# Cross-attention on one Trainium2 core: ScalarE, in place of VectorE, forms the bias of the exponentials

## The chip, the core and the metric

The kernel runs on one core of a Trainium2 chip. A core has TensorE (PE: matmuls, and the weight loads PEld beside them), VectorE (DVE), ScalarE (ACT), GpSimd (POOL) and SyncE (SP), which here only issues DMAs. The engines run their own instruction streams and wait for each other by semaphores. The metric is the device time of one execution in microseconds (us).

## The reference, cut to what matters

`x` is 2 x 2048 x 640, `ctx` 2 x 158 x 1024; 20 heads of 32 columns. The last four rows of `ctx` are the "ip" tokens.

```python
q = heads(x @ W_q)
probs_t = softmax(q @ heads(text @ W_k).T * scale)          # over 154 text tokens
text_out = probs_t @ heads(text @ W_v)
fused = q @ heads(ip @ W_k_ip).T * scale + 0.5 * cos(probs_t @ text, ip)
ip_out = (softmax(fused) * mask) @ heads(ip @ W_v_ip)
out = x + (text_out + ip_out) @ W_out + b_out
```

The change touches the softmax over the text tokens: exp(c * s - c * max(s)), where s are the raw scores of one row in PSUM and c is the row's factor, since each row of x is scaled to unit length before the queries are formed and the factor is put back here.

## The kernel before

**Preparation.** The first 115 us or so measure and split the weights and build tables (up to `prepared`). Behind them come 32 tiles n of 128 rows. They run as pairs (u = 0 and 1), some of them written out and the middle ones in a hardware loop over pairs. Each tile has five groups g = 0..4 of four heads; i = 5n + g numbers the groups.

**Order by hand.** Every engine's stream is written out by hand per group. The scores of group i + 1 are started one group ahead. The streams of one group are:

- PE: wait for `e_ready` of group i, so for the exponentials; scores of group i + 1 (L1197, into two PSUM banks); transposes of e of group i (L1256); [g = 0: last fifth of the queries, L1185; g = 3: third pass of the second half of the output product]; the product of group i - 1 (L1240, L1247); transposes of the rest (L1263); then [g = 0: `transpose_out` of tile n - 2, L1209 and L1210; g = 1: first half of the output product, L1221 and L1223, which waits for `oT_lo`, the result of `out_low`; g = 2: two passes of the second half; g = 3: transpose of x, L1173; g = 4: 60 matmuls of the queries of tile n + 2, L1185].
- DVE: `maxima` of group i + 1 (L925, then L760); [g = 1: `out_low`, L1002; g = 4: `x_low`]; `e_low` of group i (L764); [g = 2, 3: `add_residual`, L1012]; `group_dots` of group i - 1 (L941, four pairs); [g = 1: `tail_a`, L956 to L962 and L759; g = 4: `tail_b`, `row_factors`, `tail_c`].
- ACT: [g = 4: `x_high`]; `e_high` of group i (L603, 128x512); `exps` of group i + 1: the four ip scores (L603, `row_ip`), then four exponentials (L709); `copy_rest` (128x256 f16); `copy_stats` of group i - 1 (128x148); [g = 0: `out_high` of tile n - 2 (L603, 128x768); g = 1: `row_squares`, L610; g = 4: `exp_ip`, L717].
- POOL: `split_rest` of group i (L501, L502, L505) as soon as `e_ready` comes; [g = 1: `residual`, L490; g = 2: `unit_rows` of tile n + 2 (L434, L439, L444) and `text_part` (L484); g = 3, 4: `norm_inverse`, L476].
- SP: among others the 16 DMAs that stack the queries of the next tile (L378), which the scores at g = 4 wait for.

**The lines of the change.** `maxima` takes the row maximum of four heads (L925) and then waits for that result itself, and forms `s_bias` = `s_max` * `row_c` * -1 with a TENSOR_SCALAR on 128x4 values (L760). `exps` on ACT waits for `max_ready` for the ip scores, and for `bias_ready` for the exponentials. `row_factors` forms `row_c` and `row_ip` of a tile two tiles ahead; `ts` and `copy` are the helpers in whose lines (L759, L760 and L603) these instructions are recorded.

Of the kernel before, what the change touches and what calls it, by code (L numbers as in the profile page):

```python
# [34 lines left out]
P = 128  # L35
# [16 lines left out]
def xattn_program(nc, x, ctx, mask, w_q, w_k, w_v, w_k_ip, w_v_ip, w_out, b_out, out):  # L52
# [9 lines left out]
    NG = HEADS // HG  # L62
# [21 lines left out]
    with ExitStack() as stack:  # L84
        def sb(name, shape, dt=F32):
            return stack.enter_context(nc.sbuf_tensor(name, shape, dt))

        def sem(name):
# [19 lines left out]

        t_rest = sb("t_rest", [P, 2, B, NPR, 2, WR], F16)
        x_in = sb("x_in", [P, 2, C])  # L110
        x_sq, x_sqg, x_rn, row_n, row_c, row_ip = (
            sb(n, [P, 2]) for n in ("x_sq", "x_sqg", "x_rn", "row_n", "row_c", "row_ip"))
        ip_pick = sb("ip_pick", [P, B * NIP])
        fac = sb("fac", [P, 32])
        mx = sb("mx", [P, 16])
# [6 lines left out]
        def part(rows, *dims, dt=F32):  # L122
# [74 lines left out]

        (R_CTX, R_WK, R_WKI, R_WV, R_WVI, R_WQ, R_WO, KF, KIF, VF, AF, GF, G2F, WQF, WOF, C1, C2,
         RHO, WVF, YM, GSC, R_WVJ, SCR0, SCR1, SCR2, N_WVJ) = range(26)  # L200
        (N_CTX, N_WK, N_WKI, N_WV, N_WVI, N_WQ, N_WO, M0) = range(8)

        def F(k):
            return fac[:, k:k + 1]
# [396 lines left out]
        def _(act):  # L601
# [93 lines left out]
                dst = stats[:, u, g * HG:(g + 1) * HG, :].rearrange("p (b h) w -> p b h w", b=2)  # L695
                copy(dst, src[:, :, :, 0:W_G]).then_inc(stats_ready, 1)

            def exps(i, par, g, u, queries_of=None):

                act.wait_ge(max_ready, i + 1)  # L700
                src = ps[:, BANK_B:BANK_B + 2, 0:2 * TA].rearrange("p b (h t) -> p b h t", h=2)
                copy(ip_score[:, u, g * HG:(g + 1) * HG, :].rearrange("p (b h) n -> p b h n", b=2),
                     src[:, :, :, T:TA], row_ip[:, u:u + 1]).then_inc(ip_ready, 1)
                act.wait_ge(bias_ready, i + 1)
                if not (known(i) and i < NG):
                    act.wait_ge(dots, i - NG + 1)
                for j in range(HG):
                    src = ps[:, BANK_B + j // 2, (j % 2) * TA:(j % 2) * TA + T]
                    last = nc.scalar.activation(e[:, g, j, :], src, ACT.Exp, bias=s_bias[:, par, j:j + 1],  # L709
                                                scale=row_c[:, u:u + 1])  # L710
                    if j == 0 and queries_of:
                        q_high(*queries_of, 1)
                last.then_inc(e_ready, 1)
# [9 lines left out]
                copy(oT[:, HI], ps_m[:, 0:C + P].rearrange("p (c s) -> p c s", c=CC + 1)  # L723
                     ).then_inc(oT_hi, 1)

            exps(0, 0, 0, 0)
            for n, u, _b, _f in tiles(act):
                for g in range(NG):
                    i = n * NG + g
                    par = (u * NG + g) % 2  # L730
                    if g == 0 and not before(n, 1) and not (known(n) and n + 1 >= NT):
                        q_high(n + 1, 1 - u, 0)
                    if g == 4 and loads_ahead(n):
                        x_high(n + 2)
                    e_high(i, par)
                    if not (known(i) and i == NT * NG - 1):
                        beside = g == 0 and not before(n, 1) and not (known(n) and n + 1 >= NT)
                        exps(i + 1, 1 - par, (g + 1) % NG, u if g < NG - 1 else 1 - u,
                             (n + 1, 1 - u) if beside else None)
                    copy_rest(i, par)  # L740
                    if not (known(i) and i < 1):
                        copy_stats(i - 1, (g - 1) % NG, u if g >= 1 else 1 - u)
                    if g == 0 and not before(n, 2):
                        out_high(n - 2)
                    if g == 1 and loads_ahead(n):
                        row_squares(n + 2, u)
                    if g == (3 if known(n) and n + 1 >= NT else 4) and not before(n, 1):
                        exp_ip(n - 1)
# [7 lines left out]
        def _(dve):  # L756
# [46 lines left out]
            def factors(kind):  # L803
                if kind == "kT":
                    magnitude(N_CTX, 0, None, R_CTX)
                    link(ts(F(AF), F(R_CTX), 2.0 ** 9))
                    link(ts(F(GF), F(R_CTX), F(R_CTX)))
                    link(ts(F(GSC), F(GF), EPS * EPS * 2.0 ** -10))
                    link(ts(F(GSC), F(GSC), 1e-37, op0=ALU.max))
                    link(ts(F(G2F), F(GF), 2.0 ** 5))  # L810
                    link(ts(F(GF), F(GF), 2.0 ** 4))
                    dve.wait_ge(ld_k_head, 16)
                    dve.wait_ge(ld_k, 16)
                    magnitude(N_WK, 1, w_stage[:, 0], R_WK)
                    link(ts(F(KF), F(R_WK), F(R_CTX)))
                    ts(F(KF), F(KF), SCALE * 2.0 ** 4).then_inc(fac_ready, 1)
                elif kind == "v":
                    dve.wait_ge(ld_v, 16)
                    magnitude(N_WV, 2, w_stage[:, 1], R_WV)
                    link(ts(F(VF), F(R_WV), F(R_CTX)))  # L820
                    ts(F(VF), F(VF), 2.0 ** 4).then_inc(fac_ready, 1)
                elif kind == "wq":
                    dve.wait_ge(ld_q, 16)
                    magnitude(N_WQ, 3, wq_sb, R_WQ)
                    ts(F(WQF), F(R_WQ), 2.0 ** 8).then_inc(fac_ready, 1)
                elif kind == "wo":
                    dve.wait_ge(ld_out, 16)
                    magnitude(N_WO, 4, wo_sb, R_WO)
                    ts(F(WOF), F(R_WO), 2.0 ** 8).then_inc(fac_ready, 1)
                elif kind == "kip":  # L830
                    dve.wait_ge(ld_kip, 16)
                    magnitude(N_WKI, 5, w_stage[:, 0], R_WKI)
                    link(ts(F(KIF), F(R_WKI), F(R_CTX)))
                    link(ts(F(KIF), F(KIF), SCALE * 2.0 ** 4))
                    link(ts(F(SCR0), N(N_WQ), N(N_CTX)))
                    link(ts(F(SCR0), F(SCR0), 2.0 ** -14))
                    link(ts(F(C1), F(SCR0), N(N_WK)))
                    ts(F(C2), F(SCR0), N(N_WKI)).then_inc(fac_ready, 1)
                elif kind == "wv":
                    dve.wait_ge(ld_vip, 16)  # L840
                    magnitude(N_WVI, 6, w_stage[:, 1], R_WVI)
                    link(nc.vector.tensor_tensor(F(N_WVJ), N(N_WVI), N(N_WV), ALU.max))
                    link(nc.vector.reciprocal(F(R_WVJ), F(N_WVJ)))
                    link(ts(F(RHO), N(N_WV), F(R_WVJ)))
                    link(ts(F(SCR0), F(R_WVJ), F(R_CTX)))
                    link(ts(F(SCR0), F(SCR0), 2.0 ** -2))
                    link(ts(F(SCR1), F(N_WVJ), N(N_CTX)))
                    link(ts(F(SCR1), F(SCR1), 2.0 ** -12))
                    link(ts(F(YM), F(SCR1), N(N_WO)))
                    ts(F(WVF), F(SCR0), F(R_WO)).then_inc(fac_ready, 1)  # L850

            def row_factors(n, u):

                dve.wait_ge(xrn_ready, n + 1)
                if not before(n, 2):
                    dve.wait_ge(e_ready, (n - 1) * NG)
                nc.vector.reciprocal(row_n[:, u:u + 1], x_rn[:, u:u + 1]).then_inc(rown_ready, 1)
                dve.wait_ge(rown_ready, n + 1)
                ts(row_c[:, u:u + 1], row_n[:, u:u + 1], F(C1)).then_inc(rowc_ready, 1)
                ts(row_ip[:, u:u + 1], row_n[:, u:u + 1], F(C2)).then_inc(rowc_ready, 1)  # L860

            def x_low(n):
# [55 lines left out]
                      ).then_inc(job_dve, 1)  # L918
            prepared(dve)

            def maxima(i, par, g, u):

                dve.wait_ge(scores, i + 1)
                src = ps[:, BANK_B:BANK_B + 2, 0:2 * TA].rearrange("p b (h t) -> p b h t", h=2)
                nc.vector.tensor_reduce(s_max[:, par, :].rearrange("p (b h) -> p b h", b=2),  # L925
                                        src[:, :, :, 0:T], axis=AX_X, op=ALU.max).then_inc(max_ready, 1)
                dve.wait_ge(max_ready, i + 1)

                ts(s_bias[:, par, :], s_max[:, par, :], row_c[:, u:u + 1], -1.0).then_inc(bias_ready, 1)

            def e_low(i, par):
                dve.wait_ge(eT_hi, i + 1)
# [81 lines left out]
                    in1=x_res[:, u, cols], op0=ALU.mult, op1=ALU.add).then_inc(y_ready[half], 1)  # L1014

            dve.wait_ge(pip_zero, 1)
            dve.wait_ge(rowc_ready, 4)
            maxima(0, 0, 0, 0)
            for n, u, b, _f in tiles(dve):
                for g in range(NG):  # L1020
                    i = n * NG + g
                    par = (u * NG + g) % 2
                    if not (known(i) and i == NT * NG - 1):
                        if g == NG - 1:
                            dve.wait_ge(rowc_ready, 2 * n + 4)
                        maxima(i + 1, 1 - par, (g + 1) % NG, u if g < NG - 1 else 1 - u)
                    if g == 0 and not before(n, 1) and not (known(n) and n + 1 >= NT):
                        q_low(n + 1, 0)
                    if g == 1 and not before(n, 2):
# [334 lines left out]
```

## Time and profile before

| | |
|---|---|
| median of 3 runs | 891.56 us (889.6 to 891.98) |
| span of the profiled execution | 890.8 us |
| busy PE / DVE / ACT / POOL | 773.2 / 756.5 / 585.0 / 474.6 us |
| the tiles, at one period each | about 120 to 890 us, 23.0 to 23.8 us a tile in the loop |
| PE waits for `out_low` (L1221 for L1002) | 44.8 us in 31 waits |
| L760 with `row_c`, 160 times | 99.3 us, from 229 to 1504 ns each |

The profile is of one execution. Its span, from the first to the last instruction, is 0.8 us under the median of the runs. Busy shares are averages; the chain of waits says which work set the end. A duration on DVE holds what the instruction waited for once it was under way, so one instruction with a wide spread of durations is worth a look.

### The profile page before, as it was taken

The numbers are of one execution on the slowest core, as the hardware profiler recorded it, in microseconds if no ns is written. First come the engines' busy times: TensorE is split into PE (matmuls) and PEld (weight loads), VectorE is DVE, ScalarE is ACT, GpSimd is POOL, SyncE is SP. The second block draws the span as 40 slices with busy tenths as digits, with TensorE's granted clock in tenths as the row PEclk, the third lists the DMA queues.
The fourth block names the chain that finished last, engine by engine and source line by source line (L and its number), as shares of the span: only waits on it lengthen the run. The fifth ranks groups of instructions, "written<-read, shape, count | busy, mean of one in ns | idle before, by whom it ended". The sixth has DMA issues, their size and how long they took to land.

```text
span 890.8 us, 25667 instructions
## 1 busy us (share of the span) xinstructions
PE 773.2 (87%) x8509; PEld 656.0 (74%) x8509; DVE 756.5 (85%) x2583; ACT 585.0 (66%) x1593; POOL 474.6 (53%) x734
## 2 busy tenths in 40 slices
PE   5996747899999999999999999999999999999785
PEld 3664547787877788878888887778787877788663
DVE  5538957999999999999999999999999999999872
ACT  1122858677777777777777777777777777777640
POOL 1211035565656666656666666656565656666552
PEclk9997969999999999999999999999999999999987
DMA  8473121222222222222222222222222222222100
GB/s 326 163 187 119 31 75 31 61 76 73 71 69 71 70 70 70 70 70 74 74 76 75 76 75 75 61 59 60 72 74 72 71 69 71 70 70 56 54 31 30
DMA packets 49892, 70.10 MB, mean 79 GB/s; under 512 B 15320, under 2 KB 31720, under 8 KB 49840
## 3 DMA queue, kind: packets, MB, share of 16 engines
q1 hardware_dynamic: 49840, 69.45, 26.2%
q8 instruction: 28, 0.46, 0.2%
q14 instruction: 24, 0.20, 0.1%
HBM read 36.41 MB, written 10.49 MB: 53 GB/s over the span
## 4 chain that ended last, share of the span: by engine, by line
PE 57%; DVE 17%; ACT 6%; issue 5%; SPq 1%; DMA 0%; POOL 0%; DVEq 0%; ACTq 0%; POOLq 0%
PE ps L1185 14%; PE ps L1221 11%; PE ps L1240 11%; DVE area L760 6%; PE ps L1197 6%; DVE area L925 6%; ACT area L709 5%; PE ps L1256 4%; DVE area L1002 3%; PE ps L1209 2%; PE ps L1247 2%; PE ps L1223 2%; PE ps L1173 2%; PE ps L1263 1%; SPq L378 1%
## 5 line engine op out<-in xcount | busy, mean ns | idle before, releaser
L603 ACT ACTIVATE area<-ps 128x512 f16<-128x512 f32 (+7 forms) x624 | 273.6, 462 | 149.3 <-PE ps L1256 45.0
L709 ACT ACTIVATE area<-ps,area,row_c 128x150 f32<-128x150 f32 x640 | 256.3, 484 | 49.5 <-DVE area L760 47.6
L1240 PE MATMUL ps<-t_main,area 128*128 128x187 f16 x1920 | 202.5, 246 | 3.5 <-ACT area L603 2.8
L1221 PE MATMUL ps<-wo_hl,area 128*128 128x320 f16 x960 | 163.8, 305 | 44.8 <-DVE area L1002 44.8
L501 POOL TENSOR_TENSOR area<-area,p_up 128x128 f32<-128x128 f32 x160 | 63.9, 400 | 248.4 <-ACT area L709 237.4
L1240 PEld LDWEIGHTS ps<-t_main,area 128*128 128x128 f16 x1920 | 156.5, 98 | 17.4 <-issue 11.4
L941 DVE CUSTOM_DVE_ANT_0 area<-ps,area 128x150 f32<-128x150 f32 x640 | 160.7, 305 | 9.3 <-PE ps L1247 9.2
L925 DVE TENSOR_REDUCE area<-ps 128x4 f32<-128x600 f32 x160 | 125.1, 782 | 45.9 <-PE ps L1197 38.8
L764 DVE SCALAR_TENSOR_TENSOR area<-ps,area 128x512 f16<-128x512 f32 (+2 forms) x256 | 158.4, 649 | 2.1 <-ACT area L603 1.5
L1221 PEld LDWEIGHTS ps<-wo_hl,area 128*128 128x128 f16 x960 | 91.6, 99 | 82.6 <-DVE area L1002 50.3
L1185 PE MATMUL ps<-area,wq_hl 128*128 128x128 f16 x2400 | 146.1, 220 | 3.2 <-DVE area L764 3.2
L1185 PEld LDWEIGHTS ps<-area,wq_hl 128*128 128x128 f16 x2400 | 138.4, 99 | 7.9 <-issue 3.9
L476 POOL TENSOR_TENSOR area<-area,minus_half 128x10 f32<-128x10 f32 x64 | 125.1, 1955 | 8.0 <-DVE area L962 8.0
L760 DVE TENSOR_SCALAR area<-area,row_c 128x4 f32<-128x4 f32 x160 | 99.3, 621 | 5.7
L1197 PE MATMUL ps<-k_tab,area 128*128 128x154 f16 x640 | 69.4, 231 | 33.8 <-ACT area L709 19.4
L1256 PE MATMUL ps<-ident,area 128*128 128x128 f32 x640 | 96.8, 274 | 0.5 <-issue 0.5
L1197 PEld LDWEIGHTS ps<-k_tab,area 128*128 128x128 f16 x640 | 47.1, 97 | 53.6 <-issue 50.9
L1247 PE MATMUL ps<-t_rest,area 128*128 128x118 f16 x640 | 86.3, 217 | 0.0
L505 POOL TENSOR_TENSOR area<-area 128x128 f16<-128x128 f32 x160 | 68.5, 428 | 22.9
L1256 PEld LDWEIGHTS ps<-ident,area 128*128 128x128 f32 x640 | 68.7, 142 | 0.6 <-issue 0.6
L502 POOL TENSOR_TENSOR area<-area,p_up 128x128 f16<-128x128 f32 x160 | 63.9, 399 | 0.0
L1223 PE MATMUL ps<-wv_hl,area 128*128 128x320 f16 x192 | 58.3, 303 | 0.0
(110 smaller groups left out, 962.6 us busy)
## 6 DMA issues: line engine op xcount, KB each, us to landing
area<-area SPq DMA_DIRECT2D x512, 40.0 KB, 1.9
x_in<-in_x SPq DMA_DIRECT2D x32, 320.0 KB, 3.0
area<-in_x SPq DMA_DIRECT2D x32, 320.0 KB, 3.3
out<-area SPq DMA_DIRECT2D x32, 320.0 KB, 2.3
area<-in_L_xattn_W_k SPq DMA_DIRECT2D x2, 1280.0 KB, 10.3
area<-in_L_xattn_W_v SPq DMA_DIRECT2D x1, 2560.0 KB, 17.8
area<-in_L_xattn_W_k_ip SPq DMA_DIRECT2D x1, 2560.0 KB, 10.6
area<-in_L_xattn_W_v_ip SPq DMA_DIRECT2D x1, 2560.0 KB, 9.9
```

Of the source, the lines that this page charges most:

```text
L476: nc.gpsimd.tensor_tensor(n_inv[:, heads], n_sq[:, heads], minus_half[:, heads], ALU.pow).then_inc(ninv_ready, 1)
L603: return nc.scalar.activation(o, i, ACT.Copy, scale=scale)
L709: last = nc.scalar.activation(e[:, g, j, :], src, ACT.Exp, bias=s_bias[:, par, j:j + 1], scale=row_c[:, u:u + 1])
L760: return nc.vector.tensor_scalar(o, i, s1, s2, op0, op1 or ALU.mult)
L764: return nc.vector.scalar_tensor_tensor(out=o, in0=i, scalar=f, in1=high, op0=ALU.mult, op1=ALU.subtract)
L925: nc.vector.tensor_reduce(s_max[:, par, :].rearrange("p (b h) -> p b h", b=2), src[:, :, :, 0:T], axis=AX_X, op=ALU.max).then_inc(max_read ...
L941: last = nc.vector.tensor_tensor_reduce(out=e[:, g, j, :], in0=ps[:, BANK_N + j // 2, lo:lo + T], in1=e[:, g, j, :], scale=1.0, scalar=0.0 ...
L1185: last = nc.tensor.matmul(ps_m[:, k * P:(k + 1) * P], wq_hl[:, w_part, c, k * P:(k + 1) * P], xT[:, x_part, c, :], start=(first and k in ( ...
L1197: last = nc.tensor.matmul(ps[:, BANK_B + j // 2, (j % 2) * TA:(j % 2 + 1) * TA], q_stack[:, u, j, g * P:(g + 1) * P], k_tab[:, j, b, g, :] ...
L1221: nc.tensor.matmul(dst, oT[:, o_part, c, :], wo_hl[:, w_part, c, cols], start=((o_part, w_part) == PASSES[0] and c == 0), stop=False)
L1240: nc.tensor.matmul(ps[:, BANK_N + pr, hh * W:(hh + 1) * W], eT[:, par, e_part, j * P:(j + 1) * P], t_main[:, t_part, b, g * HG + j, :], st ...
L1256: last = nc.tensor.transpose(ps[:, BANK_T, j * P:(j + 1) * P], e[:, g, j, TR:T], ident[:])
```

## The change

A third row factor `row_neg` = `row_n` * (-C1) joins `row_c` and `row_ip`. ACT forms `s_bias` = `s_max` * `row_neg` as the first instruction of `exps`, behind the wait for `max_ready`. DVE's `maxima` ends with the reduction: its wait for `max_ready`, its L760 and its own waits for `rowc_ready` go. ACT gets the wait for `rowc_ready` once a tile (in the group ahead of a new tile, counting three factors a tile). In the preparation `C1N` = -C1 is one more small instruction.

```diff
-         RHO, WVF, YM, GSC, R_WVJ, SCR0, SCR1, SCR2, N_WVJ) = range(26)
+         RHO, WVF, YM, GSC, R_WVJ, SCR0, SCR1, SCR2, N_WVJ, C1N) = range(27)
...
-            def exps(i, par, g, u, queries_of=None):
+            def exps(i, par, g, u, queries_of=None, rows_of=None):
 
                 act.wait_ge(max_ready, i + 1)
+                if rows_of is not None:
+                    act.wait_ge(rowc_ready, 3 * rows_of + 3)
+                copy(s_bias[:, par, :], s_max[:, par, :], row_neg[:, u:u + 1]).then_inc(bias_ready, 1)
                 src = ps[:, BANK_B:BANK_B + 2, 0:2 * TA].rearrange("p b (h t) -> p b h t", h=2)
...
                         exps(i + 1, 1 - par, (g + 1) % NG, u if g < NG - 1 else 1 - u,
-                             (n + 1, 1 - u) if beside else None)
+                             (n + 1, 1 - u) if beside else None,
+                             n + 1 if g == NG - 1 else None)
...
                     link(ts(F(C1), F(SCR0), N(N_WK)))
+                    link(ts(F(C1N), F(C1), -1.0))
...
                 ts(row_c[:, u:u + 1], row_n[:, u:u + 1], F(C1)).then_inc(rowc_ready, 1)
+                ts(row_neg[:, u:u + 1], row_n[:, u:u + 1], F(C1N)).then_inc(rowc_ready, 1)
                 ts(row_ip[:, u:u + 1], row_n[:, u:u + 1], F(C2)).then_inc(rowc_ready, 1)
...
-            def maxima(i, par, g, u):
+            def maxima(i, par):
...
                                         src[:, :, :, 0:T], axis=AX_X, op=ALU.max).then_inc(max_ready, 1)
-                dve.wait_ge(max_ready, i + 1)
-
-                ts(s_bias[:, par, :], s_max[:, par, :], row_c[:, u:u + 1], -1.0).then_inc(bias_ready, 1)
...
             dve.wait_ge(pip_zero, 1)
-            dve.wait_ge(rowc_ready, 4)
-            maxima(0, 0, 0, 0)
+            maxima(0, 0)
...
-                        if g == NG - 1:
-                            dve.wait_ge(rowc_ready, 2 * n + 4)
-                        maxima(i + 1, 1 - par, (g + 1) % NG, u if g < NG - 1 else 1 - u)
+                        maxima(i + 1, 1 - par)
```

## Rows read from the trace of the kernel before

**Rows 1.** The page: busy time (part 1), and the chain (part 4).
```profile
PE 773.2 (87%) x8509; PEld 656.0 (74%) x8509; DVE 756.5 (85%) x2583; ACT 585.0 (66%) x1593; POOL 474.6 (53%) x734
...
PE 57%; DVE 17%; ACT 6%; issue 5%; SPq 1%; DMA 0%; POOL 0%; DVEq 0%; ACTq 0%; POOLq 0%
```

**Rows 2.** Waits: who waited for whom, total us, times, longest; whole span.
```profile
ACT area L709 <- DVE area L760: 47.6, 58, 1.2
...
PE ps L1221 <- DVE area L1002: 44.8, 31, 1.9
```

**Rows 3.** One line's instructions (L760), durations in ns min/median/max.
```profile
L760 DVE TENSOR_SCALAR area<-area,row_c x160: 229/230/1504, 116.8 to 853.9; 128x4 f32<-128x4 f32 x160
```

**Rows 4.** Timeline of a tile at g = 1: start, us, instruction, idle before it.
```profile
283.20 1.49 ACT L603 ACTIVATE area<-ps 128x148 f32<-128x148 f32 x3 [0.22 <-DVE area L941]
283.32 0.78 DVE L925 TENSOR_REDUCE area<-ps 128x4 f32<-128x600 f32 x1 [0.15 <-PE ps L1197]
...
284.07 1.54 POOL L490 TENSOR_TENSOR area<-area,bias_sb 128x640 f32<-128x640 f32 x1
...
284.14 1.50 DVE L760 TENSOR_SCALAR area<-area,row_c 128x4 f32<-128x4 f32 x1
...
285.55 0.94 DVE L1002 TENSOR_TENSOR area<-ps,area 128x768 f16<-128x768 f32 x1
...
286.55 0.85 PE L1221 MATMUL ps<-wo_hl,area 128*128 128x320 f16 x5 [1.45 <-DVE area L1002]
```

**Rows 5.** Groups by shape, 200 to 830 us: busy us, mean ns.
```profile
L603 ACT ACTIVATE area<-ps 128x148 f32<-128x148 f32 x134 | 39.3, 293 | 39.4 <-DVE area L941 34.3
L603 ACT ACTIVATE area<-ps,row_ip 128x16 f32<-128x16 f32 x135 | 37.4, 277 | 4.3 <-DVE area L925 3.9
...
L603 ACT ACTIVATE area<-ps 128x768 f16<-128x768 f32 x27 | 21.7, 805 | 0.0
```

**Rows 6.** Timeline of the same tile at g = 2 and on to g = 3.
```profile
289.48 0.78 DVE L925 TENSOR_REDUCE area<-ps 128x4 f32<-128x600 f32 x1 [0.56 <-PE ps L1197]
...
290.04 1.25 POOL L444 TENSOR_TENSOR area<-x_in,x_rn 128x640 f32<-128x640 f32 x1
...
290.29 1.03 DVE L760 TENSOR_SCALAR area<-area,row_c 128x4 f32<-128x4 f32 x1
...
291.25 1.28 POOL L484 TENSOR_TENSOR area<-area 128x640 f32<-128x640 f32 x1
291.36 1.58 ACT L709 ACTIVATE area<-ps,area,row_c 128x150 f32<-128x150 f32 x4 [0.69 <-DVE area L760]
...
291.84 0.54 DVE L1012 SCALAR_TENSOR_TENSOR area<-ps,fac,area 128x320 f32<-128x320 f32 x1
...
293.08 0.43 PE L1197 MATMUL ps<-k_tab,area 128*128 128x154 f16 x4 [0.27 <-ACT area L709]
```

**Rows 7.** Timeline of the same tile at g = 0, around the exponentials.
```profile
279.81 0.78 DVE L925 TENSOR_REDUCE area<-ps 128x4 f32<-128x600 f32 x1
...
280.97 0.48 ACT L709 ACTIVATE area<-ps,area,row_c 128x150 f32<-128x150 f32 x1
...
281.50 1.21 ACT L709 ACTIVATE area<-ps,area,row_c 128x150 f32<-128x150 f32 x3
...
282.86 0.43 PE L1197 MATMUL ps<-k_tab,area 128*128 128x154 f16 x4
```

**Rows 8.** The chain that ended last, at the same place: start, us, what.
```profile
279.20 0.27 PE ps L1197 x4
...
282.73 0.12 issue
```

**Rows 9.** Timeline at g = 1: `tail_a` beside POOL's small instructions.
```profile
287.76 0.40 POOL L502 TENSOR_TENSOR area<-area,p_up 128x128 f16<-128x128 f32 x1
287.94 0.26 DVE L956 TENSOR_TENSOR area<-area 128x20 f32<-128x20 f32 x1
...
288.69 0.22 DVE L759 TENSOR_SCALAR area<-area,fac 128x20 f32<-128x20 f32 x1
```

**Rows 10.** Timeline: SP's DMAs for the next queries, and the scores at g = 4.
```profile
282.32 10.05 SPq L378 DMA_DIRECT2D area<-area  x16
...
296.60 0.43 PE L1197 MATMUL ps<-k_tab,area 128*128 128x154 f16 x4
```

**Rows 11.** DMA issues by line over the stretch 281 to 300 us: us to landing.
```profile
area<-area SPq DMA_DIRECT2D x16, 40.0 KB, 1.9
```

More of the change, by code:

```diff
@@ L110, in xattn_program @@
         x_in = sb("x_in", [P, 2, C])
-        x_sq, x_sqg, x_rn, row_n, row_c, row_ip = (
-            sb(n, [P, 2]) for n in ("x_sq", "x_sqg", "x_rn", "row_n", "row_c", "row_ip"))
+        x_sq, x_sqg, x_rn, row_n, row_c, row_neg, row_ip = (
+            sb(n, [P, 2]) for n in ("x_sq", "x_sqg", "x_rn", "row_n", "row_c", "row_neg", "row_ip"))
         ip_pick = sb("ip_pick", [P, B * NIP])
@@ L724, in out_high @@
                      ).then_inc(oT_hi, 1)
-            exps(0, 0, 0, 0)
+            exps(0, 0, 0, 0, rows_of=0)
             for n, u, _b, _f in tiles(act):
```

## The prediction

> **What bounds the kernel now.** I read the page first: PE is busy 87% of the span and DVE 85%, and the chain that ended last lies 57% on PE and 17% on DVE [rows 1]. So PE is the main resource, but it stands still somewhere for DVE. The list of waits says where: 44.8 us in 31 waits of the output product (L1221) for `out_low` (L1002), and on ACT 47.6 us in 58 waits of the exponentials (L709) for the bias (L760) [rows 2]. Then I read the one line L760: the same 128x4 multiplication takes 229 ns at least, 230 in the median and 1504 at most [rows 3]. Its time is not its work. The page has 99.3 us for the 160 of them, and 160 x 0.23 is only 37 us, so 62 us are stalls.
>
> The timeline of one tile shows when. At g = 1, L760 starts at 284.14, right behind POOL's residual addition L490 (284.07, 1.54 us), and ends at 285.64, 0.03 us after POOL [rows 4]. At g = 2 it starts at 290.29 under POOL's L444 (290.04 for 1.25) and ends at 291.32, again 0.03 us after POOL's end [rows 6]. The other three of the tile take 0.23 us. L490 stands at g = 1 in tiles 2 to 31 (30 times), L444 at g = 2 in the 28 tiles 2 to 29 of those that have an output product: 58 in all, which is the count of ACT's waits.
>
> What it costs PE: at g = 1 `out_low` is queued behind L760 and starts at 285.55; PE idles 1.45 us for it [rows 4]. At g = 2 the exponentials start at 291.36, and PE idles 0.27 us for them at 293.08 [rows 6]. At g = 0 PE's next scores start 0.12 us after its own work, as the exponentials end at 282.71 and PE starts 0.15 us later [rows 7, 8].
>
> **Part 1: L760 leaves DVE, g = 1.** `out_low` then starts at the later of two ends: the reduction's, 283.32 + 0.78 = 284.10, and that of ACT's `out_high`, whose result it needs. The three ACT copies at 283.20 are `copy_stats`, `out_high` and `e_high`, 1.49 us together; 293 and 805 ns are the first two alone [rows 5], and the three overlap by 0.10 each (0.29 + 0.81 + 0.60 less 1.49, halved), so `out_high` ends at 283.20 + 0.29 + 0.81 - 0.10 = 284.20. So L1002 starts at 284.23, ends at 285.17, and PE can start at 285.22, not 286.55: **1.33 us**. In a tile whose L490 starts later in the same pattern I get 1.25. I take 1.29. Thirty tiles: 38.7 us. What is left of PE's idle time there is 0.1 us.
>
> Does `out_low` itself wait for L490? Its inputs are one in PSUM and one in SBUF. No row shows one fully beside L490. The nearest is L1012, also PSUM and SBUF inputs, which runs its normal 0.54 us at 291.84 inside POOL's L484 (291.25 for 1.28) [rows 6]. So I take no stall. The Trainium skill (SBUF — State Buffer, "SBUF: two separate sides") says that VectorE and GpSimd share a port pair as an exclusive lock, held for a whole instruction, against VectorE instructions in a 2-port mode or with two SBUF inputs. By that rule, the rows of L760 agree: it ends 0.03 us behind POOL both times. The same rule frees L1002.
>
> **Part 2: g = 2.** The bias no longer waits for L444, so the exponentials start about 0.5 us sooner and end 0.5 sooner, but PE waited only 0.27 for them [rows 6]; the rest goes under the output product ahead of it. 28 x 0.27 = **7.6 us**. If the ACT instruction takes 0.27 + 0.03 us in the place of the stall of 1.03, `e_ready` still comes 0.4 us ahead of PE.
>
> **Part 3: the added ACT instruction.** 160 copies of 128x4 with a factor per row. The nearest row is the ip score copy with `row_ip`, 128x16, 277 ns [rows 5]; I take 0.27. The exponentials must wait for its end; the ip scores go between, so they cost no more. Before, the first exponential came 0.04 to 0.3 us after the end of L760, or 0.38 after the end of the reduction (280.59 to 280.97) [rows 7]. After: max, 0.03, bias 0.27, 0.03, exponential. So between nothing and 0.15 us later per group. At g = 1 ACT is not on PE's path (PE has 2.5 us of output product ahead). At g = 4 it has 3.5 us of queries. At g = 3 the exponentials come up to 0.15 later, in a tie with PE's next scores, but there the following product waits longer for `copy_stats`, so I cost it at nothing. At g = 0 it counts, since PE stands on `e_ready` [rows 7, 8].
>
> The Trainium skill (ScalarE: Activation LUTs, "Rules for kernel authors") says to multiply on VectorE, not ScalarE, as it is faster per element. By that rule, the median of 230 ns against 277 agrees, and 47 ns on all 160 would be an estimated 7.5 us against the change; the rows with the stalls weigh more.
>
> **Part 4: `row_neg`.** One more 128x1 instruction on DVE at g = 4, bounded by 0 and by 0.23 us (L760's undisturbed length) [rows 3]; the issue distance to its neighbour is nearer 0.13. It stands ahead of `tail_c` and so of the next reduction at g = 0, which DVE holds up already: scores end at 279.47, the reduction starts at 279.81 [rows 7, 8]. So 0.13 + about 0.07 of Part 3 = 0.2 us at g = 0, 29 times: **5.8 us lost**; from 0 to 0.35 us each (0 to 10 us). The `C1N` step and the first tile: below 0.5 us. The wait on `rowc_ready` is for factors formed a whole tile earlier and costs nothing; behind it would stand ip scores, exponentials and PE.
>
> **Sum.** -38.7 - 7.6 + 5.8 = -40.5 us against the span of 890.8, which lies 0.8 under the median of 891.56: **851 us**. A tile goes from some 23.3 to 21.9 us.
>
> **What could be late next.** (a) `tail_a` moves 1.3 us earlier, from under POOL's L502 and L505 [rows 9] to under L501 and L502, which also move. L956 has two SBUF inputs, and L958 and L759 have L760's form; they may stall for up to 0.4 us each. DVE idles 0.56 us before the next reduction [rows 6], and 0.4 us lie ahead of `e_ready` at g = 3; beyond these it costs. (b) The queries' DMAs: the last is issued by 292.37 and lands 1.9 later, 294.3 [rows 10, 11]. The scores at g = 4 start at 296.60, after at 295.0. 0.7 us are left.
>
> **Rivals.**
> 1. *The stall is inherited, no gain.* If any DVE instruction with an SBUF operand waits for L490, `out_low` starts at 285.6 instead of 285.55. Part 1 gives nothing; -7.6 + 5.8 = -1.8: 890. Against it: L1012 inside L484. For it: L1002 starts in every tile just as POOL ends.
> 2. *Slower: the stall is inherited and ACT's bias is in series.* The added instruction stands between maximum and exponentials, at g = 0 above all. If it costs 0.55 us there (0.13 for `row_neg`, 0.27, and 0.15 of issue), 29 x 0.55 = 16 us, against 7.6 gained at g = 2: +8.4, 900. It decides when Part 1 fails and g = 0 costs over 0.26 us; with Part 1 it would take over 1.6 us per tile. For it: PE stands on `e_ready` at g = 0. Against: the measured 277 ns.
> 3. *Stalls come back in `tail_a`*, by the lock on L956 to L759. Four stalls of some 0.4 us less the slack of 0.56 and 0.4 leave about 0.5 us per tile: 28 x 0.5 = 14 us back: 865. The skill's rule (SBUF — State Buffer, same section) names two-SBUF-input instructions too, and by it this happens as soon as they overlap.
> 4. *The DMAs of the queries set the pace*: if the last lands 1.2 us later relative to PE, 0.5 us per tile, again 865.
> 5. *The change does nothing*, as the stall is not POOL's but the reduction's result that is late. Then ACT waits as long: 891 or a little more. Against it: 0.23 us in three of five groups.
>
> **How the numbers follow.** Forecast 0.75; rival 3 0.10; rival 4 0.03; rival 1 0.06; rival 2 0.04; rival 5 0.02. Within 0.3% (2.7 us, about what a measurement can tell from none) fall rival 1 and half of 5: 0.07. Slower: rival 2 and the other half: 0.05. Faster: 0.88. Range: low end with Part 1 at 1.33, no loss at g = 0: -40 - 7.6 = 844, and 2 us for waits not itemised: 842. High end: Part 1 at 1.25, 10 us lost at g = 0, rival 3 at 0.4 us per tile: -37.5 - 7.6 + 10 + 11 = -24: 868. That leaves out rivals 1, 2 and 5.
>
> **What would show it.** Right: no L760 with `row_c`; L1002 at about the end of `out_high`, 0.1 us behind the reduction's; L1221's wait for L1002 down from 44.8 us to some 3 to 8; L1002 still 0.94 us; the ACT bias near 0.27 us; the wait of L1197 for L709 near 0 at g = 3 and 0.3 at g = 0. Wrong: L1002 ending with L490 (rival 1); L956, L958 or L759 above 0.4 us and idle PE at g = 3 (rival 3); L1197 waiting for a DMA at g = 4 (rival 4); L709 waiting longest at g = 0 (rival 2).

## The result, and the profile after

The changed kernel takes **833.9 us** (median of 4 runs, 832.2 to 834.6) against 891.8 before: a ratio of 0.9347, 95% interval 0.9322 to 0.9373. That is 58 us less, where 40.5 were forecast; 833.9 lies below the range of 842 to 868. The direction was as predicted, and so was the main mechanism; one step of the chain was left out and two terms were mis-sized, and together 17 us are missing from the sum. (891.8 is the median of 4 runs; the 891.56 that the forecast counts from was that of 3.)

The page of the changed kernel, parts 1 and 4, beside [rows 1]:

```profile
PE 761.4 (91%) x8509; PEld 657.3 (79%) x8509; DVE 666.9 (80%) x2456; ACT 603.0 (72%) x1753; POOL 475.2 (57%) x734
...
PE 46%; DVE 25%; issue 10%; ACT 9%; SPq 5%; DMA 2%; POOL 1%; DVEq 0%; POOLq 0%; ACTq 0%
```

DVE lost 90 us of busy time: the 99 of L760, plus 32 small `row_neg`. ACT gained 18, less than 160 copies of 0.3 us one by one (48): ACT's rows overlap, as the copy at 270.98 and the ip scores at 271.19 do below. SP appears in the chain with 5%; that comes up again below.

Who waited for whom in the changed kernel (answers to [rows 2]; L712 is now the exponentials, L1005 `out_low`, L931 the reduction, L944 `group_dots`, L768 what was L764):

```profile
DVE area L931 <- PE ps L1197: 59.0, 100, 3.0
...
PE ps L1197 <- ACT area L712: 18.7, 33, 3.2
...
PEld ps L1221 <- DVE area L1005: 7.7, 31, 2.3
...
PE ps L1197 <- DMA area<-area: 3.2, 4, 1.7
...
PE ps L1221 <- DVE area L1005: 1.9, 1, 1.9
```

The matmuls' 44.8 us of waiting for `out_low` are down to 1.9, the weight loads' to 7.7. DVE, which PE used to wait for, now waits for PE.

The timeline of a tile at g = 0 and g = 1, the same place as [rows 7] and [rows 4]:

```profile
269.41 0.43 PE L1197 MATMUL ps<-k_tab,area 128*128 128x154 f16 x4
...
270.17 0.78 DVE L931 TENSOR_REDUCE area<-ps 128x4 f32<-128x600 f32 x1
...
270.98 0.30 ACT L603 ACTIVATE area<-area,row_neg 128x4 f32<-128x4 f32 x1
271.19 0.26 ACT L603 ACTIVATE area<-ps,row_ip 128x16 f32<-128x16 f32 x1
...
271.39 0.48 ACT L712 ACTIVATE area<-ps,area,row_c 128x150 f32<-128x150 f32 x1
...
273.01 1.88 ACT L603 ACTIVATE area<-ps 128x256 f16<-128x256 f16 x4
273.06 0.31 DVE L944 CUSTOM_DVE_ANT_0 area<-ps,area 128x150 f32<-128x150 f32 x1
...
273.28 0.43 PE L1197 MATMUL ps<-k_tab,area 128*128 128x154 f16 x4 [0.20 <-ACT area L712]
...
274.45 0.95 DVE L1005 TENSOR_TENSOR area<-ps,area 128x768 f16<-128x768 f32 x1
...
274.51 1.55 POOL L490 TENSOR_TENSOR area<-area,bias_sb 128x640 f32<-128x640 f32 x1
...
275.45 0.85 PE L1221 MATMUL ps<-wo_hl,area 128*128 128x320 f16 x5
```

Three things to see. `out_low` (L1005) takes its 0.95 us beside POOL's L490. It starts 0.06 us ahead of L490 here, so this tile does not yet say whether it would be held up from behind; e1 below does. The exponentials at g = 0 start 0.44 us behind the end of the reduction (270.95 to 271.39), where it was 0.38 before. And `out_low` starts 1.17 us behind the scores of g = 1 (273.28 to 274.45), where the prediction's working gives 284.23 - 282.86 = 1.37. Those 0.20 us per tile are the first thing that the prediction did not have. ("The scores of g = 1" are the L1197 that PE issues in its stream of g = 1.)

The instrument for all that follows is the distance between the starts of L1197 from group to group, read from the timelines at 250 to 400 us. Where there are two values, tiles alternate: the first goes from the g = 1 of a tile with u = 1 to the g = 1 of the next, the second from u = 0. "A tile" is the sum of such a row, from g = 1 to g = 1; hundredths vary from tile to tile.

| kernel | g1 to g2 | g2 to g3 | g3 to g4 | g4 to g0 | g0 to g1 | a tile | median us |
|---|---|---|---|---|---|---|---|
| before | 6.15 | 4.07 / 4.23 | 3.52 | 5.66 | 4.20 / 3.82 | 23.60 / 23.38 | 891.8 |
| changed | 4.62 | 3.65 | 3.56 | 5.58 | 4.25 / 3.87 | 21.66 / 21.28 | 833.9 |
| e1, bias from PSUM | 4.89 | 3.65 | 3.59 | 5.67 | 4.26 / 3.88 | 22.06 / 21.67 | 844.7 |
| e2, short L490 | 4.88 | 4.08 / 4.24 | 3.52 | 5.66 | 4.20 / 3.83 | 22.35 / 22.13 | 851.2 |
| e3, ACT at g = 1 | 4.84 | 4.22 / 3.64 | 3.52 | 5.66 | 4.33 / 3.95 | 22.57 / 21.62 | 856.1 |
| e11, ACT at g = 2 | 6.15 | 3.65 | 3.52 | 5.66 | 4.32 / 3.94 | 23.29 / 22.92 | 881.1 |
| e5, ACT at g = 0, 1 | 4.62 | 4.14 / 4.28 | 3.52 | 5.65 | 4.39 / 4.01 | 22.33 / 22.1 | 852.4 |
| e9, two SBUF inputs | 6.16 | 4.06 / 4.22 | 3.52 | 5.62 | 4.28 / 3.90 | 23.64 / 23.42 | 892.6 |
| e10, ACT copies twice | 4.63 | 3.64 | 3.74 | 5.41 | 4.59 / 4.21 | 22.00 / 21.63 | 843.6 |

The whole change gives 1.53 us at g1 to g2, 0.42 to 0.58 at g2 to g3, and nothing worth naming elsewhere.

### The profile page after: what moved, and what is told of

The parts are those of the page before. It is cut to its first block, busy times and chain, and to the rows that moved or that the text cites. A ratio compares the mean times of both kernels' runs of the same rounds, so it can differ in the third digit from the quotient of the medians.

```text
span 832.8 us, 25699 instructions
## 1 busy us (share of the span) xinstructions
PE 761.4 (91%) x8509; PEld 657.3 (79%) x8509; DVE 666.9 (80%) x2456; ACT 603.0 (72%) x1753; POOL 475.2 (57%) x734
## 4 chain that ended last, share of the span: by engine, by line
PE 46%; DVE 25%; issue 10%; ACT 9%; SPq 5%; DMA 2%; POOL 1%; DVEq 0%; POOLq 0%; ACTq 0%
PE ps L1221 14%; PE ps L1240 10%; DVE area L944 6%; SPq L378 5%; PE ps L1256 5%; ACT area L603 5%; DVE area L768 4%; ACT area L712 4%; PE ps L1197 4%; PE ps L1156 3%; DVE area L931 3%; PE ps L1223 3%; PE ps L1185 3%; PE ps L1247 2%; DVE mx L780 1%
## 5 line engine op out<-in xcount | busy, mean ns | idle before, releaser
L603 ACT ACTIVATE area<-ps 128x512 f16<-128x512 f32 (+7 forms) x624 | 269.5, 465 | 128.6 <-PE ps L1256 53.3
L712 ACT ACTIVATE area<-ps,area,row_c 128x150 f32<-128x150 f32 x640 | 256.7, 487 | 0.0
L501 POOL TENSOR_TENSOR area<-area,p_up 128x128 f32<-128x128 f32 x160 | 65.1, 407 | 203.0 <-ACT area L712 191.9
L768 DVE SCALAR_TENSOR_TENSOR area<-ps,area 128x512 f16<-128x512 f32 (+2 forms) x256 | 159.6, 652 | 22.9 <-ACT area L603 21.1
L931 DVE TENSOR_REDUCE area<-ps 128x4 f32<-128x600 f32 x160 | 125.1, 782 | 64.5 <-PE ps L1197 59.0
L944 DVE CUSTOM_DVE_ANT_0 area<-ps,area 128x150 f32<-128x150 f32 x640 | 161.3, 308 | 9.0 <-PE ps L1247 8.8
L1240 PEld LDWEIGHTS ps<-t_main,area 128*128 128x128 f16 x1920 | 158.3, 98 | 10.7 <-issue 7.2
L1221 PE MATMUL ps<-wo_hl,area 128*128 128x320 f16 x960 | 161.9, 303 | 2.3 <-DVE area L1005 1.9
L476 POOL TENSOR_TENSOR area<-area,minus_half 128x10 f32<-128x10 f32 x64 | 125.2, 1957 | 7.7 <-DVE area L965 7.7
L1197 PE MATMUL ps<-k_tab,area 128*128 128x154 f16 x640 | 69.7, 231 | 32.5 <-ACT area L712 18.7
L1197 PEld LDWEIGHTS ps<-k_tab,area 128*128 128x128 f16 x640 | 46.8, 98 | 48.9 <-issue 40.7
L1247 PEld LDWEIGHTS ps<-t_rest,area 128*128 128x128 f16 x640 | 57.7, 98 | 0.0
```

What stands on the lines that cost most here:

```text
L476: nc.gpsimd.tensor_tensor(n_inv[:, heads], n_sq[:, heads], minus_half[:, heads], ALU.pow).then_inc(ninv_ready, 1)
L603: return nc.scalar.activation(o, i, ACT.Copy, scale=scale)
L768: return nc.vector.scalar_tensor_tensor(out=o, in0=i, scalar=f, in1=high, op0=ALU.mult, op1=ALU.subtract)
L944: last = nc.vector.tensor_tensor_reduce(out=e[:, g, j, :], in0=ps[:, BANK_N + j // 2, lo:lo + T], in1=e[:, g, j, :], scale=1.0, scalar=0.0 ...
L1197: last = nc.tensor.matmul(ps[:, BANK_B + j // 2, (j % 2) * TA:(j % 2 + 1) * TA], q_stack[:, u, j, g * P:(g + 1) * P], k_tab[:, j, b, g, :] ...
L1221: nc.tensor.matmul(dst, oT[:, o_part, c, :], wo_hl[:, w_part, c, cols], start=((o_part, w_part) == PASSES[0] and c == 0), stop=False)
```

## Experiments: is it POOL, and which instructions does it hold up?

The theory: L760, with one input and its output in SBUF, is held up until a POOL instruction that started before it ends. Rival: DVE's small instruction is late anyway, for the result of the reduction ahead of it.

**e1: the bias stays on DVE, but its input lies in PSUM.**

```diff
-        s_max = part(P, 2, HG)
+        s_max = ps[:, BANK_B, 400:400 + 2 * HG].rearrange("p (a h) -> p a h", a=2)
...
+                act.wait_ge(bias_ready, i + 1)
                 src = ps[:, BANK_B:BANK_B + 2, 0:2 * TA].rearrange("p b (h t) -> p b h t", h=2)
...
-                act.wait_ge(bias_ready, i + 1)
```

> The kernel before, with DVE still forming the bias, but the row maxima kept in PSUM, so that L760 has a PSUM input (the ip scores on ACT wait for the bias, so that the two engines don't read the bank at once). Theory A (L760 stalls because an instruction with its one input and its output in SBUF is held up by POOL): L760 at about 0.23 us in all 160, L490 and L444 notwithstanding, PE's waits for L1002 gone, time near 840 us (the changed kernel's 834 plus 0.2 us a tile for L760 on DVE). Theory B (the bias stalls wherever its input lies, as it is POOL's running that holds up DVE's small instructions): two L760 a tile still above 1 us and the time within 3 us of 891.6.

Measured: 844.7 us, ratio 0.9463 (0.9448 to 0.9479). The line L760, with durations in ns min/median/max, against [rows 3]:

```profile
L760 DVE TENSOR_SCALAR area<-ps,row_c x160: 220/222/224, 116.0 to 807.1; 128x4 f32<-128x4 f32 x160
```

And a tile at g = 1, beside [rows 4]:

```profile
275.65 1.54 POOL L490 TENSOR_TENSOR area<-area,bias_sb 128x640 f32<-128x640 f32 x1
275.72 0.22 DVE L760 TENSOR_SCALAR area<-ps,row_c 128x4 f32<-128x4 f32 x1
...
275.86 0.95 DVE L1002 TENSOR_TENSOR area<-ps,area 128x768 f16<-128x768 f32 x1
```

The same arithmetic, on the same engine, behind the same reduction, 0.07 us behind the same POOL instruction, with the input moved: no stall in 160, and 47 of the 58 us are there. The rival falls. Theory A, though 4.7 us above its time. The last row settles `out_low`, too: it starts 0.21 us behind L490 in all 30 tiles and takes 0.95 to 0.96 us.

**e2: POOL's L490 cut to 4 columns, in the kernel before.**

```diff
-                nc.gpsimd.tensor_tensor(x_res[:, u, :], x_res[:, u, :], bias_sb[:], ALU.add
+                nc.gpsimd.tensor_tensor(x_res[:, u, 0:4], x_res[:, u, 0:4], bias_sb[:, 0:4], ALU.add
```

> The kernel before, with POOL's residual addition L490 cut from 640 to 4 columns (the other columns of the output bias are not added; b_out is all zeros). Theory A (POOL's instruction is what L760 waits for at g = 1): L760 above 1 us falls from 58 to 28 or so, PE's waits for L1002 fall from 45 us to under 10, and the time falls by 30 x 1.33 = 40 us, to 852. Theory B (the stall is the wait for the reduction's own result): L760 stays as it was, 891. If L1002 itself had been held up too, no other number comes out here; run e8 tells that.

Measured: 851.2 us, ratio 0.9535 (0.951 to 0.956). Waits of that kernel:

```profile
ACT area L709 <- DVE area L760: 21.2, 28, 0.8
...
PE ps L1221 <- DVE area L1002: 6.3, 26, 1.9
```

58 waits became 28, those of g = 2. So L490 holds up L760 at g = 1, and L444, untouched, the rest. (This kernel leaves the output bias out in 636 of the 640 columns. The expectation's aside that `b_out` is all zeros is wrong; it has no bearing on the time.)

**e9: the bias on DVE as a TENSOR_TENSOR with two SBUF inputs.**

```diff
-                    ts(s_bias[:, par, :], s_max[:, par, :], row_c[:, u:u + 1], -1.0).then_inc(bias_ready, 1)
+                    nc.vector.tensor_tensor(s_bias[:, par, :], s_max[:, par, :],
+                                            repeated(row_neg[:, u:u + 1], 1, HG), ALU.mult).then_inc(bias_ready, 1)
```

> The bias on DVE in all groups, as a TENSOR_TENSOR of s_max and row_neg, repeated over the four heads: two SBUF inputs, SBUF output. 
Measured: 892.6 us, ratio 1.0007 (0.9993 to 1.002): nothing gained. Its line and its waits:

```profile
L937 DVE TENSOR_TENSOR area<-area,row_neg x160: 161/164/1498, 117.3 to 855.8; 128x4 f32<-128x4 f32 x160
...
  ACT area L714: 46.0, 58
```

The undisturbed instruction is shorter (0.16 us against 0.23) and stalls in the same 58 places. Two SBUF inputs are held up too; one in PSUM, alone (e1) or with one in SBUF (`out_low`), is not. The Trainium skill (SBUF — State Buffer, "SBUF: two separate sides") names VectorE instructions in a 2-port mode or with two SBUF inputs as those that exclude a GpSimd instruction (for two inputs, one that reads SBUF), for the whole of the one that starts first. The stalls of e9 under the 128x640 instructions and the free `out_low` agree with it, but not POOL's pow, which holds up neither form (last section); there the measurement decides. In which mode L760 runs no run shows.

**e8: the changed kernel with L490 cut to 4 columns.**

The other columns of the output bias are left out again.

> The changed kernel with POOL's residual addition L490 cut to 4 columns (the other columns of the output bias are not added). Theory A (nothing of DVE that counts is held up by L490 any more, out_low among it): 834 within 2 us, out_low at 0.95 us. Theory B (L490 still delays DVE): some us faster, down to 820.

Measured: 831.7 us, ratio 0.9323 (0.9295 to 0.9351), against 0.9347 (0.9322 to 0.9373) for the changed kernel. The distances are those of the changed kernel to 0.01 us in every group. What DVE does under L490 no longer costs anything.

## Experiments: where does the gain arise?

**e4: the changed kernel with L760 back on DVE, its result read by nobody.**

```diff
+                dve.wait_ge(max_ready, i + 1)
+                if not (known(i) and i < 2):
+                    dve.wait_ge(spare_done, i - 1)
+                ts(s_spare[:, par, :], s_max[:, par, :], row_c[:, u:u + 1], -1.0).then_inc(spare_done, 1)
```

> The changed kernel, and DVE again forms minus maximum times row factor behind each reduction, with the same instruction and waits as before, into a tile that nobody reads. Theory A (most of the gain is that out_low is no longer queued behind a stalled instruction): the stalls of 1.5 and 1.0 us are back on DVE, PE waits for out_low again, 45 us of the 58 are lost, 880; the exponentials at g = 2 stay free, which keeps 14 us. Theory B (the gain is that the exponentials start sooner): at most 10 us are lost, 834 to 844.

Measured: 884.0 us, ratio 0.9906 (0.9889 to 0.9922). The timeline at g = 1, and it is [rows 4] again although ACT has its bias long before:

```profile
281.71 1.54 POOL L492 TENSOR_TENSOR area<-area,bias_sb 128x640 f32<-128x640 f32 x1
...
281.78 1.50 DVE L766 TENSOR_SCALAR area<-area,row_c 128x4 f32<-128x4 f32 x1
...
283.19 0.95 DVE L1011 TENSOR_TENSOR area<-ps,area 128x768 f16<-128x768 f32 x1
...
284.20 0.58 PE L1230 MATMUL ps<-wo_hl,area 128*128 128x320 f16 x3 [1.51 <-DVE area L1011]
```

So most of the gain is DVE's queue, as the prediction had it: `out_low` stood behind an instruction that had nothing to do with it. The distances split the two parts: g1 to g2 is 6.15 us again, as before the change, while g2 to g3 stays at 3.65, as after it, though L766 takes 1.03 us or more there in all 28 tiles. At g = 1 the queue counts, at g = 2 the moment at which ACT gets its bias.

**e3: the change at g = 1 alone.** DVE keeps L760 in the other groups; `row_neg` is there. e5 and e11 differ from it only in the list of groups:

```diff
+        BIAS_BY_ACT = (1,)
...
-                copy(s_bias[:, par, :], s_max[:, par, :], row_neg[:, u:u + 1]).then_inc(bias_ready, 1)
+                if own_bias:
+                    copy(s_bias[:, par, :], s_max[:, par, :], row_neg[:, u:u + 1]).then_inc(bias_ready, 1)
```

> The change at g = 1 alone: ACT forms the bias of the group started there, DVE the other four of a tile. A tile gains 1.52 us at g = 1 by the trace, where 1.33 was worked out. Theory A (the other 0.19 us come from g = 0, where L760's undisturbed 0.2 us stood in the DVE chain that ends in group_dots, and through copy_stats and out_high sets the start of out_low): 1.33 x 30 = 40 us, 852. Theory B (all of it is local to g = 1): 1.52 x 30 = 46 us, 846.

Measured: 856.1 us, ratio 0.9616 (0.9596 to 0.9637); its runs lie wide, 849.7 to 859.7, and the profiled one spans 848.7. So the time doesn't decide. The distances do: g1 to g2 is 4.84, a gain of 1.31, not 1.53. `out_low` starts 1.37 us behind the scores in most tiles, as the prediction's working has it, and its 1.29 for the local term is right. In this kernel the stall at g = 2 is gone in every second tile (3.64 beside 4.22), without the change touching it. The rows of two such tiles say why (L766 is what was L760, L445 what was L444):

```profile
280.78 1.25 POOL L445 TENSOR_TENSOR area<-x_in,x_rn 128x640 f32<-128x640 f32 x1
280.88 1.18 DVE L766 TENSOR_SCALAR area<-area,row_c 128x4 f32<-128x4 f32 x1
...
303.45 0.23 DVE L766 TENSOR_SCALAR area<-area,row_c 128x4 f32<-128x4 f32 x1
303.50 1.29 POOL L445 TENSOR_TENSOR area<-x_in,x_rn 128x640 f32<-128x640 f32 x1 [0.16 <-POOL x_rn L440]
```

Whichever starts first runs undisturbed. L766 starts ahead of L445 in 12 tiles and takes 0.23 us in each; it starts behind it in 16 and takes 1.09 us or more in each. A twentieth of a microsecond decides over one.

**e5: the change at g = 0 and g = 1.**

> The change at g = 0 and g = 1 alone: ACT forms the bias of the groups started there, DVE the other three. With the change at g = 1 alone the distance from the scores of g = 1 to those of g = 2 fell from 6.15 to 4.84 us, with the whole change to 4.62. Theory A (the missing 0.22 us are L760's undisturbed turn at g = 0, in the DVE chain that ends in group_dots and releases copy_stats, out_high and out_low in turn): 4.62 here, and out_low starts 1.16 us behind the scores, not 1.37. Theory B (they belong to g = 2 to 4): 4.84 as with g = 1 alone. Time by A about 891.6 - 30 x 1.53 = 846 or, if stalls at g = 2 go in half of the tiles as before, 839; by B 7 us more.

Measured: 852.4 us, ratio 0.9549 (0.9524 to 0.9574). Timeline of this kernel (`out_low` is L1010, the scores L1205):

```profile
277.63 0.43 PE L1205 MATMUL ps<-k_tab,area 128*128 128x154 f16 x4 [0.34 <-ACT area L714]
...
278.80 0.95 DVE L1010 TENSOR_TENSOR area<-ps,area 128x768 f16<-128x768 f32 x1
```

`out_low` comes 1.17 us behind the scores and g1 to g2 is 4.62: theory A, to the hundredth. L760's *undisturbed* turn at g = 0, which nobody waited for in the list of waits, stood ahead of `q_low`, `e_low` and `group_dots` on DVE; those release `copy_stats` and with it `out_high` on ACT, and that releases `out_low`. The stalls of g = 2 stayed in all tiles, so A's time is its 846. The 6 us above it are what the expectation left out and the distances show: g0 to g1 is 0.19 us longer than before (`row_neg` and ACT's copy), and g2 to g3 0.05 to 0.07, of which I have no explanation.

**e11: the change at g = 2 alone.**

> The change at g = 2 alone. Theory A (the stall behind L444 costs PE the distance between starts, 4.07 or 4.23 us from the scores of g = 2 to those of g = 3 against 3.65 once it is gone, which is 0.43 or 0.58 us a tile, and row_neg costs 0.12): 28 x 0.5 less 30 x 0.12 gives 10 us less, 882. Theory B (it costs PE the 0.27 us that stand as idle time ahead of L1197 in one of the tiles): 28 x 0.27 less 3.6 gives 4 us less, 888. The distance is 3.65 by A, 3.80 to 3.96 by B.

Measured: 881.1 us, ratio 0.9885 (0.9859 to 0.9911). The distance is 3.65: theory A. The idle time that stands ahead of L1197 in a row, 0.27 us, is not what the wait costs. The last matmul ahead of it is recorded as 0.30 us long, and in an undisturbed sequence the next one starts 0.13 to 0.14 behind its start. Start to start, 4.07 less 3.65, it is 0.42. This kernel also has `row_neg` without ACT's copy at g = 0: g0 to g1 is 0.12 us longer than before, where the prediction gave `row_neg` 0.13.

**e10: ACT's copy twice.**

```diff
+                copy(s_spare[:, par, :], s_max[:, par, :], row_neg[:, u:u + 1]).then_inc(spare_done, 1)
                 copy(s_bias[:, par, :], s_max[:, par, :], row_neg[:, u:u + 1]).then_inc(bias_ready, 1)
```

> The changed kernel with ACT's 128x4 copy twice, the first into a tile that nobody reads: each group's exponentials start about 0.2 us later, the distance at which two such copies follow each other. Theory A (only at g = 0 does PE stand on the exponentials; at g = 1, 2 and 4 they are hidden, and at g = 3 nearly): the distance from the scores of g = 0 to those of g = 1 grows by 0.2 us, the others by under 0.05: 834 + 30 x 0.2 = 840. Theory B (ACT is on the path in every group): 5 x 0.2 x 32 = 32 us, 866.

Measured: 843.6 us, ratio 0.946 (0.9435 to 0.9485): 9.7 us for 160 more copies, nearer to A's 840 than to B's 866, but both are off: g0 to g1 grows by 0.34 us, not 0.2, and g3 to g4 by 0.18, where A has under 0.05. Together with g4 to g0, which shrinks by 0.17, that is 0.35 us a tile, nearly two copies (the second of a pair adds 0.19). The rows show where the other one is. The scores of g = 4 come 0.18 us later, and with them all that DVE does up to the reduction at g = 0. PE's scores at g = 0 do not wait for DVE and lose nearly nothing; the reduction behind them does, and starts 0.92 or 1.29 us behind them, where it was 0.76 or 1.13. So a second copy is paid for twice a tile, at g = 0 and at g = 3; the tie that the prediction saw at g = 3 took the first copy (3.56 beside 3.52) but not two.

**e7: the sign in the reduction, no `row_neg`.**

```diff
-                                        src[:, :, :, 0:T], axis=AX_X, op=ALU.max).then_inc(max_ready, 1)
+                                        src[:, :, :, 0:T], axis=AX_X, op=ALU.max, negate=True).then_inc(max_ready, 1)
...
-                copy(s_bias[:, par, :], s_max[:, par, :], row_neg[:, u:u + 1]).then_inc(bias_ready, 1)
+                copy(s_bias[:, par, :], s_max[:, par, :], row_c[:, u:u + 1]).then_inc(bias_ready, 1)
...
-                ts(row_neg[:, u:u + 1], row_n[:, u:u + 1], F(C1N)).then_inc(rowc_ready, 1)
```

> The changed kernel without row_neg: the reduction on DVE writes minus the maximum, and ACT's copy takes row_c. One 128x1 instruction less on DVE per tile at g = 4. Theory A (the prediction's: it delays the reduction at g = 0 and so PE's scores of g = 1 by 0.12 us): 30 x 0.12 = 3.6 us less, 830, and the distance from the scores of g = 0 to those of g = 1 falls from 3.87 to 3.75 us. Theory B (it is hidden, since PE and ACT's e_high come as late): 834.

Measured: 830.8 us, ratio 0.9319 (0.9293 to 0.9344). Distances g0 to g1: 4.13 / 3.76, so 0.12 and 0.11 less, as A says; `row_neg` is worth what the prediction gave it. But in every second tile (those with u = 1, the 3.76), `out_low` stands 1.26 instead of 1.17 us behind the scores and g1 to g2 is 4.74: there it is given back at once. To see whether anything is left, both again on one chip:

> The changed kernel again, on the same chip as the next one, so that the two can be told apart: 834 us.

> The changed kernel with the minus sign in the reduction and no row_neg, again. Theory A (0.11 us a tile, as the distance between the scores of g = 0 and g = 1 shows): 3 us under the changed kernel of this call, 831. Theory B (the lower time before was another chip's): within 1 us of it.

Measured: 833.0 us (832.3 to 834.3) for the changed kernel and 831.7 (829.9 to 835.9) for the negated one; ratios 0.9344 (0.9331 to 0.9356) and 0.9334 (0.9312 to 0.9356). These intervals overlap nearly whole: a version that is as good, with one instruction and one factor less, and not shown to be faster.

## Why the prediction was wrong

**What bounds the kernel: right.** The 62 us of stalls in L760, their two places in a tile, their cause in L490 (e1, e2) and L444 (e1, and the two kinds of tile in e3), and the way from L760 through `out_low` to PE (e4).

**Part 1, out_low: the local term right, a term missing.** The step that failed took ACT's `out_high` at 284.20 for the earliest start and kept that time as it was before. But `out_high` stands behind `copy_stats`, which waits for `group_dots`, and that DVE chain had an L760 in it too, at g = 0. Removing a step everywhere removes it also from the chain that sets the next limit. Predicted 1.29 us, local term measured 1.31 (e3), with g = 0 1.53 (e5): 30 x 0.22 = 6.6 us. The L760 of the other three groups were set aside because no stall lay on them.

**Part 2, g = 2: mechanism right, mis-sized.** 0.27 us of idle time in one row were taken as the cost. Start to start it is 0.42 and 0.58, the mean 0.50: 28 x 0.23 = 6.4 us.

**Parts 3 and 4, g = 0: the two costs right, a credit missing.** ACT's copy and `row_neg` were given 0.2 us; with L760 still at g = 4, e5 shows 0.19. In the whole change it is 0.05, and g4 to g0 gets 0.08 shorter. The reduction at g = 0 stands 0.76 or 1.13 us behind its scores there, in e5 0.90 or 1.28. With the 0.08, that is 0.22 to 0.23 us, the length of one undisturbed L760. The one at g = 4 stood in the DVE chain ahead of that reduction, so its turn would be the credit; but e5 differs from the whole change at g = 2, 3 and 4, and no run takes it out at g = 4 alone. 30 x 0.2 = 6 us. So all three errors have one sign: 6.6 + 6.4 + 6 = 19 us. The miss is 17; the other 2 us are not accounted for one by one. The last two of the 32 `out_low`, behind the loop, gain little: they come 17.5 and 14.8 us after the one before, which is only 0.1 and 0.6 us less than in the kernel before.

Two figures of the working are a little off without moving the forecast: a tile before took 23.5 us in the mean (23.60 and 23.38), not 23.3, and in rival 3 four stalls of 0.4 less the slack of 0.96 are 0.64 us, not 0.5.

**The unknown costs.** `out_low` under L490: no stall, as taken from L1012; e1 shows it in 30 tiles, e3 with `out_low` 0.14 us or more behind L490 in 29. ACT's copy: 0.30 us, where 0.27 was taken; so the instruction did become slower than on DVE (0.23), as the Trainium skill's rule (ScalarE: Activation LUTs, "Rules for kernel authors") would have it, and the kernel faster all the same. The stall in `tail_a` (rival 3) exists: L961, the copy that was L958, takes 0.41 us under POOL's L501 in the tile shown above, and in 10 of the 32; in the others it takes 0.2 at most.

```profile
276.84 0.45 POOL L501 TENSOR_TENSOR area<-area,p_up 128x128 f32<-128x128 f32 x1 [0.79 <-ACT area L712]
276.94 0.41 DVE L961 COPY area<-area 128x80 f32<-128x80 f32 x1
...
278.38 0.78 DVE L931 TENSOR_REDUCE area<-ps 128x4 f32<-128x600 f32 x1 [0.54 <-PE ps L1197]
```

It is paid from DVE's idle time, of which 0.54 us are still left. The queries' DMAs (rival 4) are late in 4 waits of 3.2 us together, and SP is in the chain. Rivals 1 and 2 need an `out_low` that L490 holds up, which e1 and e3 refute. Rival 5 falls with e1.

**The range.** Its low end took the best of each term that had been written down. None of its bounds stood for a term that was missing, and the "2 us for waits not itemised" came from no row.

## What to carry to other kernels

When an instruction is taken out of an engine's stream everywhere, follow every turn of it, not the ones with stalls alone: an undisturbed turn in a chain that releases the next limit is worth its full length. Take what a wait costs from the distance between starts, compared with the same sequence undisturbed, since the idle time in a row is shorter by the tail of the matmul before. A tiny instruction with a wide spread of durations is worth more attention than its work, and here moving its input to PSUM (e1) mended it nearly as well as moving it to another engine, 47 of 58 us.

## What the runs showed of the hardware

A DVE instruction of 128x4 elements took up to 1.5 us beside a POOL TENSOR_TENSOR of 128x640, and only with SBUF inputs, one (up to 1504 ns) or two (1498); with its one input in PSUM it took 220 to 224 ns in all 160. It ended 0.01 to 0.04 us behind POOL's instruction, and was held up only where POOL's had started first: 0.05 us ahead of it, it took 0.23 us (e3). Not expected: POOL's pow (L476) does not do this. Timeline of the kernel before at g = 3:

```profile
294.30 1.96 POOL L476 TENSOR_TENSOR area<-area,minus_half 128x10 f32<-128x10 f32 x1
...
294.37 0.23 DVE L760 TENSOR_SCALAR area<-area,row_c 128x4 f32<-128x4 f32 x1
```

L760 starts 0.07 us behind it, as it does behind L490, and runs undisturbed; so it does all 60 times that it lies inside a pow of L476, and so does the form with two SBUF inputs in e9 (0.16 to 0.17 us, 60 times), although pow reads SBUF as well. What sets the two apart was not tried.
